# Loading for the second message passing inside the table stage, and a store that two stages share

**Trace summary.** One profiled execution on the slowest core, in us unless ns is written; L12 is line 12 of the kernel. 1 busy time (PEld: TensorE's weight loads), 2 busy tenths in 40 slices (PEclk: granted clock), 3 DMA queues, 4 the chain that ended last, 5 costly groups with the idle time before them and its releaser, 6 DMA issues. The chain is left out here.

```text
span 4484.5 us, 68349 instructions
## 1 busy us (share of the span) xinstructions
PE 3971.6 (89%) x17822; PEld 2245.4 (50%) x17885; DVE 3430.3 (76%) x9345; ACT 2710.4 (60%) x7150; POOL 2821.3 (63%) x2744
## 2 busy tenths in 40 slices
PE   8999968889888899699568999998989999999958
PEld 3456635555555444466444444444445555555543
DVE  8524439999999977577728888888888888888873
ACT  3223328888888811233437777777777777777720
POOL 3777767777777611032417777777777777777600
PEclk9999979999999999799779999999999999999978
DMA  5342238888888621576768999999999999999853
GB/s 187 118 147 68 70 100 259 257 258 258 258 256 259 220 84 47 191 235 192 246 245 216 222 220 224 223 226 220 221 226 225 221 226 222 223 224 227 174 182 128
DMA packets 361556, 897.21 MB, mean 200 GB/s; under 512 B 60367, under 2 KB 112574, under 8 KB 360921
## 3 DMA queue, kind: packets, MB, share of 16 engines
q0 software_dynamic: 209424, 663.87, 56.7%
q1 hardware_dynamic: 140927, 208.96, 14.2%
q10 hardware_dynamic: 10842, 20.21, 1.2%
HBM read 672.18 MB, written 221.11 MB: 199 GB/s over the span
## 5 line engine op out<-in xcount | busy, mean ns | idle before, releaser
L2152 POOL DMA_INDIRECT mid_acc<-m_out,m_il x416 | 688.5, 1655 | 151.0 <-issue 103.1
L2142 POOL DMA_INDIRECT m_drow<-mid_drow,m_ig x416 | 419.2, 1008 | 261.7 <-issue 114.8
L2551 PE MATMUL m_pws<-m_w_s,m_hid 32*128 32x512 f32 x832 | 466.9, 643 | 118.7 <-DVE m_msg L2228 92.0
L869 POOL DMA_INDIRECT s_kv<-mid_kv_rows,keep_slot x440 | 427.9, 972 | 214.5 <-PE s_pm L1063 167.3
L1063 PE MATMUL s_pm<-s_kv,keep_free 128*128 128x260 f32 x1760 | 474.5, 392 | 73.2 <-ACT s_kv L1009 70.1
L419 POOL DMA_INDIRECT mid_slots<-sort_rec,f_row x416 | 422.6, 1016 | 141.5 <-issue 95.1
L2559 PE MATMUL m_pm<-m_msg,m_same 128*128 128x512 f32 x832 | 481.5, 661 | 12.5 <-ACT m_out L2378 12.0
L2441 PEld LDWEIGHTS m_pip<-keep_ident,m_drow 128*128 128x128 f32 x2496 | 362.6, 201 | 240.3 <-issue 196.9
L2142 POOL DMA_INDIRECT m_srow<-mid_srow,m_ig x416 | 402.6, 968 | 126.8 <-issue 123.1
L2552 PE MATMUL m_pwf<-m_w_f,m_hid 32*128 32x512 f32 x832 | 471.1, 648 | 0.0
L1009 ACT ACTIVATE s_kv<-s_kv 128x64 f32<-128x64 f32 x1760 | 461.5, 334 | 0.0
(11 more groups left out here) (399 smaller groups left out, 8856.0 us busy)
## 6 DMA issues: line engine op xcount, KB each, us to landing
mid_ys<-e_y SPq DMA_DIRECT2D x57, 256.0 KB, 3.3
e_line<-in_src_lines POOLq DMA_DIRECT2D x52, 256.0 KB, 4.4
m_line<-in_src_lines SPq DMA_DIRECT2D x104, 128.0 KB, 6.0
m_xT<-mid_xhT SPq DMA_DIRECT2D x100, 128.0 KB
g_a<-mid_acc SPq DMA_DIRECT2D x50, 256.0 KB, 3.9
keep_w<-in_w SPq DMA_DIRECT2D x16, 512.0 KB, 8.7
s_kv<-mid_kv_rows,keep_slot POOLq DMA_INDIRECT x440, 5.3
mid_slots<-sort_rec,f_row POOLq DMA_INDIRECT x416, 2.1
```

Of the source, the lines that this page charges most:

```text
L869: pool.indirect_dma_start(kv[:, t % R, :], None, io["kv_rows"], bass.IndirectOffsetOnAxis(ap=keep.slot[:, t, 0:1], axis=0),).then_inc(s_g[ ...
L2142: pool.indirect_dma_start(row, None, table, bass.IndirectOffsetOnAxis(ap=ig[:, n, t:t + 1], axis=0),).then_inc(s_g[t % S], 16)
L2152: pool.indirect_dma_start(io["acc1"][k % NACC], bass.IndirectOffsetOnAxis(ap=il[:, t:t + 1], axis=0), out[:, k % R, :], None, compute_op=A ...
L2551: pe.matmul(pws[k % 2][:], hid[lanes, par, 0:P], w_s2[lanes, :], start=True, stop=True)
```

**Old kernel.**

| | us |
|---|---|
| median of 3 runs (4505.63 to 4518.85) | 4509.43 |
| the profiled execution | 4487.24 |
| its span | 4484.5 |
| table stage, first to last | 2132.2 to 2323.4 |
| start of the edge stage, up to POOL's 13th tile | 2323.4 to 2372.9 |
| rest of the edge stage | 2372.9 to about 4264 |

**Computes.**

```python
pre = irrep_linear(x, W_pre0, b_pre0, W_pre1)             # by node
p0, p1 = split_irreps(pre)
ip1 = einsum('eum,eum->eu', p1[edge_dst], p1[edge_src]) / 3.0   # by edge
s0 = concatenate([p0[edge_dst], p0[edge_dst], ip1])
g = silu(concatenate([x0, n1]) @ W_g1 + b_g1) @ W_g2 + b_g2     # by node
x = irrep_linear(x0 and x1 gated by g, W_nd0, b_nd0, W_nd1)     # by node: self_x
w = ssp(edge_attr @ W_f1) @ W_f2 * (ssp(s0 @ W_s1) @ W_s2)      # by edge
out = segment_sum(messages(x[edge_src], edge_sh, w), edge_dst) + self_x
```

**Modification.** It makes four edits.

1. Tiles for weights, indices, lines and attributes of the edge stage (`allocate_ahead`) are allocated before the table stage and live through both. Their 17 loads are issued by SP in the table stage: 4 after the stores of the second pass (indices, `w_c`, `sh`), 12 after the third (the small edge weights), and `w_mix` after the fourth. SP waits for them at the end of the table stage. ACT's issues of them are gone; the load of `half` moves to SP, and lines and attributes are still loaded in the edge stage.
2. The store into the sums counts on a semaphore of its own, `s_sums`. ACT no longer waits for it before it overwrites the receiver rows, and the table stage no longer waits for it at its end. The edge stage does, in three places: SP after its first line and attributes, POOL before its loop (after the first 10 tiles are asked for), DVE after its first four pairs. The tile `srow` is allocated first, so that it lies where the edge stage puts tiles that are written only behind these waits.
3. DVE's four clears stand behind its first four pairs.
4. The weight sum stands before the second `back_rows`, and the first `square_sums` inside it, before its fifth step. PE waits for the weight sum only in `destinations`.

```diff
+def allocate_ahead(nc, s):
+    a = Kept()
+    a.w_c, a.w_s2, a.w_f2, a.w_f1 = s.sb("w_c", [P, HID]), s.sb("w_s2", [P, D]), s.sb("w_f2", [P, D]), s.sb("w_f1", [P, HID])
+    a.sh, a.W = s.sb("sh", [P, ET, 4]), s.sb("w_mix", [P, KC, 3 * D])
+    a.ig, a.il = s.sb("ig", [P, 2, ET], I32), s.sb("il", [P, ET], I32)
+    a.line, a.attr = s.sb("line", [P, 4, 4, P], I16), s.sb("attr", [P, 2, D])
...
 def tables1(nc, io, keep):
     with Stage(nc, "t1") as s:
+        srow = s.sb("srow", [P, U, D])
...
-        ROUT = 64
+        ROUT = 48
...
-                    sp.dma_start(sums[:, U * i:U * (i + 1), :], srow[:]).then_inc(s_rout, 16)
+                    sp.dma_start(sums[:, U * i:U * (i + 1), :], srow[:]).then_inc(ahead.s_sums, 16)
+                def edge_weights(k):
+                    if k == 0:
+                        sp.dma_start(ahead.ig[:].rearrange("p k t -> p (k t)"), io["gather_ix"][:, :]).then_inc(ahead.s_ix, 16)
+                        sp.dma_start(ahead.il[:], io["lead_ix1"][:, :]).then_inc(ahead.s_ix, 16)
+                        sp.dma_start(ahead.w_c[:], io["w_s1"][2 * P:3 * P, :]).then_inc(ahead.s_w, 16)
+                        sp.dma_start(ahead.sh[:], io["sh"].rearrange("p (t k) -> p t k", k=4)).then_inc(ahead.s_w, 16)
+                    elif k == 1:
+                        for n in range(4):
+                            rows = slice(HID * n, HID * (n + 1))
+                            sp.dma_start(ahead.w_s2[rows, :], io["w_s2"][:, :]).then_inc(ahead.s_w, 16)
+                            sp.dma_start(ahead.w_f2[rows, :], io["w_f2"][:, :]).then_inc(ahead.s_w, 16)
+                            sp.dma_start(ahead.w_f1[rows, :], io["w_f1"][:, :]).then_inc(ahead.s_w, 16)
+                    elif k == 2:
+                        sp.dma_start(ahead.W[:], io["w_mix1"].rearrange("(c p) n -> p c n", p=P)).then_inc(ahead.s_mixw, 16)
                 for i in range(NB):
                     body(i)
+                    edge_weights(i - 1)
+                sp.wait_ge(ahead.s_ix, 32)
+                sp.wait_ge(ahead.s_w, 224)
+                sp.wait_ge(ahead.s_mixw, 16)
...
-                def back_rows(i):
+                def back_rows(i, between=None):
                     for j in range(U + 2):
+                        if j == 4 and between:
+                            between(0)
...
-                back_rows(1)
                 vec.wait_ge(s_w, 16 * LOADS)
                 vec.tensor_tensor(w_s[:, 0, :], w_s[:, 0, :], w_s[:, 1, :], ALU.add).then_inc(s_wab, 1)
-                square_sums(0)
+                back_rows(1, square_sums)
...
                 def destinations(i):
+                    pe.wait_ge(s_wab, 1)
...
                 pe.wait_ge(s_w, 16 * LOADS)
-                pe.wait_ge(s_wab, 1)
 def edges1(nc, io, keep):
...
-                sp.dma_start(ig[:].rearrange("p k t -> p (k t)"), io["gather_ix"][:, :]).then_inc(s_ig, 16)
-                sp.dma_start(il[:], io["lead_ix1"][:, :]).then_inc(s_il, 16)
...
+                        if g == 1:
+                            sp.wait_ge(ahead.s_sums, 16 * NB)
+                            sp.dma_start(half[:], io["half"][:, :]).then_inc(s_half, 16)
...
-                pool.wait_ge(s_ig, 16)
+                pool.wait_ge(ahead.s_ix, 32)
                 for k in range(GATHER):
                     gather(0, k)
-                pool.wait_ge(s_il, 16)
+                pool.wait_ge(ahead.s_sums, 16 * NB)
...
                 for k in range(B):
                     pair(0, k)
+                vec.wait_ge(ahead.s_sums, 16 * NB)
+                vec.memset(val[:, :, P:P + 1], 1.0).then_inc(s_val, 1)
...
-                act.dma_start(w_c[:], io["w_s1"][2 * P:3 * P, :]).then_inc(s_w, 16)
-                for n in range(4):
...
-                act.dma_start(W[:], io["w_mix1"].rearrange("(c p) n -> p c n", p=P)).then_inc(s_mixw, 16)
-                act.dma_start(half[:], io["half"][:, :]).then_inc(s_half, 16)
```

More of the change, by code:

```diff
@@ L1706, in _ @@
                         output(n - 2)
+def allocate_ahead(nc, s):
[4 more added lines that the diff above has]
+    a.line, a.attr = s.sb("line", [P, 4, 4, P], I16), s.sb("attr", [P, 2, D])
+    a.s_w, a.s_mixw, a.s_ix, a.s_sums = (nc.alloc_semaphore(name=f"ahead_{n}") for n in (
+        "edge_weights", "mixer_weights", "indices", "sums_begun"))
+    a.sems = [a.s_w, a.s_mixw, a.s_ix, a.s_sums]
+    return a
 def tables1(nc, io, keep):
@@ L1739, in tables1 @@
         NORM = STATS + 3
-        ROUT = 64
+        ROUT = 48
         LOADS = 11
+        ahead = keep.ahead
         with nc.Block() as block:
@@ L1839, in node_row @@
                         need(vec, s_rout, ROUT * i)
+                        need(vec, ahead.s_sums, 16 * i)
                     vec.tensor_tensor(srow[:, j, 0:P], pr[j % 2][:, 0:P], b_nd0[:], ALU.add)
@@ L2027, in edges1 @@
         BW = B * P
-        w_c, w_s2, w_f2 = s.sb("w_c", [P, HID]), s.sb("w_s2", [P, D]), s.sb("w_f2", [P, D])
-        sh = s.sb("sh", [P, ET, 4])
-        W, half = s.sb("w_mix", [P, KC, 3 * D]), s.sb("half", [P, 2])
+        ahead = keep.ahead
+        s.sems += ahead.sems
+        w_c, w_s2, w_f2, w_f1, sh, W, ig, il, line, attr = (
+            ahead.w_c, ahead.w_s2, ahead.w_f2, ahead.w_f1, ahead.sh, ahead.W, ahead.ig, ahead.il, ahead.line, ahead.attr)
+        half, xT, q, key = s.sb("half", [P, 2]), s.sb("xT", [P, 2, D]), s.sb("q", [P, D]), s.sb("key", [P, D])
         G, DH2 = 4, D // 2
         SLOTS, FOLD = EU // 2, NT + 1
-        xT, q, key = s.sb("xT", [P, 2, D]), s.sb("q", [P, D]), s.sb("key", [P, D])
         val, kvs = s.sb("val", [P, KC, P + 1]), keep.kv
@@ L2059, in edges1 @@
             "steps", "distances", "same", "messages", "sums", "rows"))
-        s_mixw, s_half, s_extra, s_wp, s_heads = (s.sem(n) for n in ("mixer_weights", "half", "output_biases", "output_weights", "heads"))
+        s_half, s_extra, s_wp, s_heads = (s.sem(n) for n in ("half", "output_biases", "output_weights", "heads"))
         s_kvT, s_kvw, s_zq, s_rq, s_ps, s_qd, s_x1 = (s.sem(n) for n in (
@@ L2120, in _ @@
                             attributes(0)
-                    h, part = g // ahead - 1, g % ahead
+                        if g == 1:
+                            sp.wait_ge(ahead.s_sums, 16 * NB)
+                            sp.dma_start(half[:], io["half"][:, :]).then_inc(s_half, 16)
+                    h, part = g // per_slot - 1, g % per_slot
                     if kv_node(h) is not None:
@@ L2176, in _ @@
             def _(vec):
-                vec.memset(val[:, :, P:P + 1], 1.0).then_inc(s_val, 1)
-                vec.memset(two[:], 1.0).then_inc(s_two, 1)
-                vec.memset(ksum[:], 0.0).then_inc(s_two, 1)
-                vec.memset(kvs[:], 0.0).then_inc(s_kvs, 1)
-                vec.wait_ge(s_w, 224)
+                vec.wait_ge(ahead.s_w, 224)
                 vec.tensor_scalar(w_c[:], w_c[:], 1.0 / 3.0, None, ALU.mult).then_inc(s_pre, 1)
@@ L2914, in program @@
                 run(experts0)
-            run(tables1)
-        with Stage(nc, "keep3") as s3:
-            keep.kv = s3.sb("kv", [P, KC, P + 1])
-            run(edges1)
-            run(merge1)
+            with Stage(nc, "ahead") as s2:
+                keep.ahead = allocate_ahead(nc, s2)
+                run(tables1)
+                with Stage(nc, "keep3") as s3:
+                    keep.kv = s3.sb("kv", [P, KC, P + 1])
+                    run(edges1)
+                    run(merge1)
         run(norm_rows, "n2")
```

25 lines of the change are left out of this document (10 added, 15 removed).

**Forecast.** POOL's indirect DMAs were taken to set the passing's pace, so an earlier start moves everything behind it. 1.5 + 11.7 + 8.1 + 1.8 + 11.0 = 34.1 us off 4509.4 gave 4475 us, range 4458 to 4499.

**Outcome.** Faster: a run takes 0.8% less time than it did.

| | before | after |
|---|---|---|
| median of 5 runs each, us | 4508.19 (4505.25 to 4518.85) | 4468.81 (4462.7 to 4485.76) |
| the profiled execution, its span | 4487.24, 4484.5 | 4468.81, 4467.0 |

The ratio is 0.992 with a 95% interval from 0.9893 to 0.9946, faster by 0.5 to 1.1%. On another chip, where the changed kernel was run again beside the kernel before, it was 0.9925 (0.9905 to 0.9945), 4463.8 against 4494.4 us. Predicted were 34.1 us less; the two ratios are worth 36 and 34 us, and the medians fell by 39.4 and 30.6. The two spans differ by only 17.5 us, because the long middle of the passing was 14 us longer in the profile of after, and the profile of before, 4487.24 us, is an execution shorter than any of the five timed runs. Experiments 9 and 12 are about that.

A forecast was written before the change was run, and what follows sets the result against it.

The forecast's parts named there:

- edit 4, first pass: First pass of the table stage: PE no longer waits for the weight sum, 1.5 us gained, at most 2.3, at least 0.
- edit 2, waits, with the clock behind them: Later four table-stage passes: ACT's wait for the sums store shrinks, 11.7 us, plus 8.1 us of slow clock behind it.
- edit 2, end of the stage: End of the table stage: last store lands earlier for the barrier, 3.0 us less the backlog, 1.8 us gained.
- start of the passing: From the barrier to POOL's thirteenth tile: earlier gathers and loads moved ahead save 11.0 us, lower bound 3.8.
- rest of the passing: Passing after POOL's thirteenth tile: 1889 us stay within 4; a change over 10 would disprove that only starts move.
- the clock term: Behind ACT's former wait in four passes: PE's clock no longer drops, 8.1 us gained, 0 at the other end.
- the sign: Profile marks to look for: table stage 23 us shorter, POOL's first gather under 0.5 us behind the barrier.
- the clock stays low: Rival, table-stage passes: PE's granted clock falls anyway, 8.1 us less gained, 4483 us; chance 0.17.
- SP's queue and `w_mix` (backlog 1.2): Table stage: SP's 17 issues take 7.7 us, delaying receiver stores; backlog ahead of the last sender store 1.2 us.
- `w_mix` stands in the way: Rival, end of the table stage: backlog ahead of the last sender store 10.5 us instead of 1.2, 4485 us; chance 0.12.
- lead given back: Rival, passing: POOL starts 11 us earlier but meets unready PE or DVE, 9 us go, 4484 us; chance 0.08.
- pace: Rival, passing loop: each tile 0.115 us longer, 47.8 us against 34.1, slower at 4523 us; chance 0.07.

The follow-up runs named there:

- 9: The changed kernel run again with no edit, on another chip beside the kernel before: ratio 0.9925, 4463.8 against 4494.4 us.
- 12: The kernel before, run and profiled again with no edit: ratio 1.0009 to the kernel before.
- 1: The changed kernel, but ACT waits again for the store into the sums: ratio to the kernel before 0.9981, table stage 190.5 us.
- 5: The kernel before with the weight-sum edit alone (weight sum earlier, square sums inside the second `back_rows`): ratio to the kernel before 1.0013.
- 3: The changed kernel, but POOL issues `w_mix` after its last table-stage gather: ratio to the kernel before 0.9936, third pass 33.3 us.
- 10: The changed kernel with the weight-sum edit alone undone: ratio to the kernel before 0.9952, first pass 62.6 us.
- 8: The changed kernel, but `w_mix` alone loaded at the start of the passing from ACT's queue: ratio to the kernel before 0.9944, start 43.6 us.
- 6: The changed kernel, but the two index tables alone loaded by SP at the start of the passing: ratio to the kernel before 0.9954, start 42.0 us.
- 2: The changed kernel, but all 17 loads issued in the edge stage again: ratio to the kernel before 0.9958, start 46.4 us.

**Why the prediction was right.**

Total (4475 predicted, 4468.8 measured), range and sign held. Term by term, in us; the column "pair 1" is the first pair of profiles, "pair 2" the second (12 less 9, taken on different chips, each the longest execution of its kernel there):

| term | predicted | pair 1 | pair 2 |
|---|---|---|---|
| edit 4, first pass | 1.5 | 2.1 | -0.3 |
| edit 2, waits, with the clock behind them | 11.7 + 8.1 | 15.4 | 18.2 |
| edit 2, end of the stage | 1.8 | 3.8 | 3.5 |
| start of the passing | 11.0 | 10.6 | 10.6 |
| together | 34.1 | 31.9 | 32.1 |
| rest of the passing | 0 | -14.2 | 5.1 |

The sum came out closer than its terms, and that is in part luck: the clock term was 3 to 6 us too large and the first pass up to 1.8, the waits and the end of the stage together 3 us too small. The stage got 21.2 us shorter, and 21.5 in pair 2, where the sign said 23. The spans of pair 2 differ by 42.3 us; 4.3 more than the table has lie ahead of the table stage.

**The waits (11.7).** Right in mechanism and a little small: all 13.0 us went, since the sender store had landed each time before ACT came, where I had left 0.3 us in each pass. Shown by 1; 5 shows what the wait costs by itself, 3.4 us in a pass where it was 3.8 long.

**The clock (8.1).** The step is right where it was worked out: behind the former wait of the second pass the stretch takes 4.06 us, predicted 4.03. It is too large as a term, because the clock also falls elsewhere: of the second to fourth passes those without a fall take 24.8, those with one 26.4, and the first pair had two of these; the fifth pass had a fall in both profiles of the change (24.7 at 0.93, against 23.3 at 1.00 in 3). What the waits leave of the passes' gain is 2.4 us in the first pair and 5.4 in the second. The rival "the clock stays low" was thus partly true, with a price of 3 to 6 us instead of 8.1. The prediction put the slow clock down to PE's idle gap, and quoted the Trainium skill (TensorE: Matmul & The Clock Gate, "HAM oscillation — how this bites in real kernels") for gaps that bring it back each time. The traces agree in part: behind the new idle 5.1 us of the first pass the products run at half pace, but in 5 the clock stays at 1.00 behind an idle 3.2 us, and in the kernel before it fell behind 3.05. The gap is not the whole condition, and what else there is stays open.

**The first pass (1.5).** Not confirmed: over the profiles of before and of the change the pass is as long with the edit as without (10, 12). The reason given for the small size fits the rows: ACT had its biased scalars only 0.8 us earlier, although PE had its products 7.6 us earlier. The low end of the bounds, 0, was the value.

**SP's queue and `w_mix` (backlog 1.2).** The 17 issues took 15.8 us and not 7.7. The delay of the receiver stores came as described (6 us in the fifth pass) and nobody waited for them. The backlog at the last sender store was nothing: it landed in time for a barrier 5.7 us behind the last issue. That is what makes the end of the stage 3.5 to 3.8 instead of 1.8; without a backlog the step gives 3.0. The rival "`w_mix` stands in the way" falls for its place in SP's queue (8), and experiment 3 shows the other side: from another queue, and issued earlier, the load did stand in the way, where I had thought it could be passed.

**The start of the passing (11.0).** 10.6, from the right parts. The index tables give 3.1 (6), the mixer's weights 4.7 (8), the rest about 3 (2). The first gather came at 0.66, not 0.15 (the sign asked for under 0.5; why it takes 0.66 is open); the ninth pair at 26.8, predicted 24.5 to 26.7; from there 12.1 us were left, predicted 12.6.

**The rest of the passing.** "1889 us stay within 4" failed as a statement on one profile, and by its own rule the view that only starts move would be wrong. The profiles don't bear that out: before alone ranges over 20 us (12), so a 14 us difference is no sign of a lead given back or of another pace. A loss of a few us would not show under that scatter. What failed is taking one profile's length of a 1900 us stretch for the program's. The rivals "lead given back" and "pace" find no support: with the passing code of before the stretch takes 1889, 1907 and 1910 us, with that of the change 1889 to 1910.

**What to carry to other kernels.**

Read which buffer each store of a counted semaphore reads: a wait for one count over stores of two buffers makes a writer wait for stores that don't concern it, here 13 us and 2 to 5 more of slow clock, and once 8.5 us when another load was put in between. A load of weights can be free in an earlier stage: it was here when it was issued behind the stores that are awaited, in their queue, and it cost 8.5 us when an idle engine issued it at once, ahead of one of them. Before a difference in a long stretch is explained, profile the same program twice: the table stage of 170 to 190 us repeated here within 0.2 us (its single passes within 1.6), while the 1900 us loop differed by 20.

**What was not expected of the hardware.**

TensorE's granted clock fell to 0.50 for 3 to 17 us at a time inside a loop in which PE is 93% busy, at other places in each execution. It cost 36 to 60 us of lost slices per execution, and the long falls go together with a scatter of 20 us in the length.

A granted clock of 1.00 outlasted an idle 3.2 us of PE (experiment 5, fourth pass), where in the kernel before it was 0.50 behind idle gaps of 3.2 and 2.7 at the same step of the third and fourth passes.

SP's issue of five stores of 0.26 MB each took 4.4 us in the first pass of the changed kernel, 8 to 10 behind two row stores and 15.4 behind those and `w_mix`. I read that as a full queue that holds up the engine that issues, and all that it issues next; no run takes it apart.

Of two sender stores of equal size one landed in 5 us and the other released its waiter after 12.2, beside a 3.1 MB load from another queue, with 412 GB/s moved in all.
